# AdaLN, attention and a routed FFN: router logits taken from a wider output product, with no transpose of x1

### Which function is being tuned?

```python
# B, T, D = 16, 512, 256; 8 experts, top 2, capacity 1024 rows per expert and choice
def attn(x):
    q, k, v = split(x @ Wqkv + bqkv)
    q, k = q / norm(q), k / norm(k)
    kv = sum(k * v, over tokens)
    return (q * kv) @ Wout + bout
sa, ca, ga, sb, cb, gb = split(silu(c) @ wmod)       # one row of 256 each per batch
ga, gb = sign(ga) * max(abs(ga), 0.25), sign(gb) * max(abs(gb), 0.25)
h  = layernorm(x) * (1 + ca) + sa
x1 = x + ga * attn(h)
h2 = layernorm(x1) * (1 + cb) + sb
scores = softmax(h2 @ router_w)                      # logits: 8 per token
w, e = top_k(scores, 2)
out = x1 + gb * (sum over both choices of w * gelu(h2 @ w1[e]) @ w2[e] + bias)   # rows over capacity give 0
```

### What does the change do?

It computes the logits without x1 in turned form. With R the router's columns of a batch, from which their mean over the 256 features is now taken in the setup, x1 R is the sum of three parts. The first is the attention output times R: the product `Wout * ga` times R is formed once for all batches in the setup (Wout is transposed there, four 128x128 blocks), and per batch it rides as eight more columns of the output product (`DE` = 264 in place of 256). The second is the normed x, which was already transposed for the first stage, times R, scaled by the deviation `dev1`; ScalarE copies that transpose (`x_kept`) and TensorE multiplies it (`x_logits`). The third is `bout * ga` times R, a constant row. Each output tile now has a PSUM bank of its own, used in turn by two, so that tile j waits for x1 of tile j-2, and VectorE takes tile by tile (`attended`). The lists of stages of ScalarE, TensorE and VectorE have a new order.

```diff
     router_sb2 = sb("router_sb2", [P, C, B, E])
-    router_sums = sb("router_sums", [P, 2, B, E])
+    router_gates = sb("router_gates", [P, C, B, E])
+    router_bias = sb("router_bias", [P, C, B, E])
+    router_sums = sb("router_sums", [P, 3, B, E])
+    gate_cols = sb("gate_cols", [P, 2 * C, B])
+    wout_T = sb("wout_T", [P, C, D])
+    router_out = sb("router_out", [P, C, B, E])
...
-    wo_hi = sb("wo_hi", [P, C, D], F32R)
-    wo_lo = sb("wo_lo", [P, C, D], F32R)
+    wo_g = sb("wo_g", [P, C, DE])
+    wo_hi = sb("wo_hi", [P, C, DE], F32R)
+    wo_lo = sb("wo_lo", [P, C, DE], F32R)
...
+    xnT = [wmod_sb[:, :, 0:T], wmod_sb[:, :, 2 * D:2 * D + T]]
+    dev1 = sb("dev1", [P, XDEEP, J])
+    x_part = sb("x_part", [P, J, E])
...
-    ps_o = ps_qo[:, :, :].rearrange("p a (b d) -> p (a b) d", d=D)
+    ps_o = ps_qo[:, :, 0:DE]
...
+            act.activation(dev1[:, m % XDEEP], ln1[:, :], ACT.Exp, scale=0.5)
             act.activation(rs1[:, :], ln1[:, :], ACT.Exp, scale=-0.5).then_inc(s["rs1_ready"], 1)
 
...
-        def x1_turned(m, i, par):
-            act.wait_ge(s["x1T_done"], m + 1)
-            after(act, "log_done", m)
-            act.activation(x1T[:, :, :], ps_T[:, :, :], ACT.Copy).then_inc(s["x1T_ready"], 1)
+        def x_kept(m, i, par):
+            act.wait_ge(s["xT_ready"], m + 1)
+            act.wait_ge(s["hlo_ready"], m + 1)
+            if m == 1:
+                act.wait_ge(s["rmod_ready"], 1)
+            after(act, "xlog_done", m - 1)
+            act.activation(xnT[m % 2], ps_T[:, :, :], ACT.Copy).then_inc(s["xnT_ready"], 1)
+
+        def first_kept(m, i, par):
+            if m != 1:
+                x_kept(m, i, par)
+
+        def second_kept(m, i, par):
+            if m == 0:
+                x_kept(1, 0, 1)
+
+        def wout_turned(m, i, par):
+            if m == 0:
+                act.wait_ge(s["gcols_done"], 1)
+                act.activation(wout_T[:, :, :], ps_s[:, :].rearrange("p (c d) -> p c d", c=C),
+                               ACT.Copy).then_inc(s["woutT_ready"], 1)
 
...
         pipeline(act, [(modulated, 2), (k_tile(0), 1), (norm2(0), -1), (k_tile(1), 1), (norm2(1), -1),
-                       (k_tile(2), 1), (deviation1, 3), (norm2(2), -1), (k_tile(3), 1), (norm2(3), -1), (k_length, 1),
-                       (second_modulated, 1), (share_parts, -1), (q_length, 0), (norm1, 3), (x1_turned, 0),
-                       (deviation2, 0), (q_parts, 1), (out_weights, 1)])
+                       (k_tile(2), 1), (norm2(2), -1), (k_tile(3), 1), (k_length, 1), (second_modulated, 1),
+                       (wout_turned, 1), (deviation1, 3), (share_parts, -1), (norm2(3), -1), (q_length, 0), (norm1, 3),
+                       (first_kept, 2), (second_kept, 1), (deviation2, 0), (q_parts, 1), (out_weights, 1)])
 
...
@@ -586,11 +617,21 @@
                 pe.wait_ge(s["bq_ready"], 1)
                 mod_columns(3, 4)
                 mod_columns(4, 3).then_inc(s["rmod_ready"], 1)
+                pe.wait_ge(s["gates_ready"], 1)
+                pe.wait_ge(small_in, 48)
+                for a, g in enumerate((GA, GABOUT)):
+                    for c in range(C):
+                        at = 160 + (a * C + c) * B
+                        pe.transpose(ps_m[:, at:at + B], gate_rows[:, g, c * P:(c + 1) * P], ident[0:B, 0:B])
+                for c in range(C):
+                    for f in range(C):
+                        last = pe.transpose(ps_s[:, c * D + f * P:c * D + (f + 1) * P],
+                                            wout_sb[:, f, c * P:(c + 1) * P], ident[:, :])
+                last.then_inc(s["gcols_done"], 1)
 
...
+        def router_weights(m, i, par):
+            if m == 0:
+                pe.wait_ge(s["router_steps"], RPARTS)
+                pe.wait_ge(s["woutT_ready"], 1)
+                for f in range(C):
+                    for c in range(C):
+                        pe.matmul(ps_s[:, f * B * E:(f + 1) * B * E], wout_T[:, c, f * P:(f + 1) * P],
+                                  router_gates[:, c].rearrange("p b e -> p (b e)"),
+                                  start=(c == 0), stop=(c == C - 1))
+                for c in range(C):
+                    last = pe.matmul(ps_s[:, 2 * B * E:3 * B * E], ones_f[:, :],
+                                     router_bias[:, c].rearrange("p b e -> p (b e)"),
+                                     start=(c == 0), stop=(c == C - 1))
+                last.then_inc(s["rout_done"], 1)
+
...
             pe.wait_ge(s["qsq_ready"], m + 1)
-            after(pe, "slog_ready", m)
...
                 tok = slice(j * P, (j + 1) * P)
+                to = ps_o[:, j % 2]
                 for c in range(C):
-                    pe.matmul(ps_o[:, j], q_hi[:, c, tok], wo_hi[:, c], start=(c == 0), stop=False)
-                    pe.matmul(ps_o[:, j], q_hi[:, c, tok], wo_lo[:, c], start=False, stop=False)
-                    last = pe.matmul(ps_o[:, j], q_lo[:, c, tok], wo_hi[:, c], start=False, stop=(c == C - 1))
-            last.then_inc(s["o_done"], 1)
-
-        def x1_turn(m, i, par):
-            pe.wait_ge(s["x1_ready"], m + 1)
-            after(pe, "hhi_ready", m + 3)
-            after(pe, "hlo_ready", m + 3)
+                    pe.matmul(to, q_hi[:, c, tok], wo_hi[:, c], start=(c == 0), stop=False)
+                    pe.matmul(to, q_hi[:, c, tok], wo_lo[:, c], start=False, stop=False)
+                    last = pe.matmul(to, q_lo[:, c, tok], wo_hi[:, c], start=False, stop=(c == C - 1))
+                last.then_inc(s["o_tiles"], 1)
+
+        def route(m, i, par):
+            if m > 1:
+                x_logits(m)
+
+        def first_routes(m, i, par):
+            if m == 0:
+                x_logits(0)
+                x_logits(1)
+
+        def x_logits(m):
+            pe.wait_ge(s["xnT_ready"], m + 1)
+            after(pe, "qln_ready", m - 1)
+            after(pe, "xpart_ready", m)
+            if m == 0:
+                pe.wait_ge(s["rout_ready"], 1)
             for j in range(J):
                 for c in range(C):
-                    last = pe.transpose(ps_T[:, c, j * P:(j + 1) * P], x1[:, j, c * P:(c + 1) * P], ident[:, :])
-            last.then_inc(s["x1T_done"], 1)
...
-        pipeline(pe, [(x_turned, 2), (kv_tiles, 1), (second_turned, 1), (router_columns, 1), (ranks, -1),
-                      (router_sums_of, 0), (q_lengths, 0), (output, 0), (kv_sums, 1),
-                      (x1_turn, 0), (q_product, 1), (route, 0)], (-1, row_products), (-1, setup_waits))
+        pipeline(pe, [(x_turned, 2), (kv_tiles, 1), (second_turned, 1), (router_columns, 1), (router_sums_of, 1),
+                      (ranks, -1), (first_routes, 0), (q_lengths, 0), (output, 0), (kv_sums, 1),
+                      (router_weights, 1), (q_product, 1), (route, 2)], (-1, row_products), (-1, setup_waits))
...
+                sums = ps_m[:, 256:256 + 2 * B * E].rearrange("p (a b e) -> p a b e", a=2, b=B)
+                dve.tensor_copy(router_sums[:, 0:2], sums).then_inc(s["rsums_out"], 1)
+                dve.wait_ge(s["rsums_out"], 1)
+                for c in range(C):
+                    last = dve.scalar_tensor_tensor(router_cb[:, c], router_sums[:, 0], -1.0 / D, router_cb[:, c],
+                                                    ALU.mult, ALU.add)
+                last.then_inc(s["router_steps"], 1)
+                dve.wait_ge(s["router_steps"], CENTRED)
+                for c in range(C):
+                    for part, at in ((router_gates, c), (router_bias, C + c)):
+                        last = dve.tensor_tensor(part[:, c], gate_cols[:, at].unsqueeze(2).broadcast_to([P, B, E]),
+                                                 router_cb[:, c], ALU.mult)
+                last.then_inc(s["router_steps"], 1)
...
             dve.wait_ge(s["kvc_ready"], m + 1)
             after(dve, "wohi_ready", m)
             after(dve, "wolo_ready", m)
+            dve.tensor_tensor(wo_g[:, :, D:DE], router_out[:, :, m],
+                              kv_cols[:, :].unsqueeze(2).broadcast_to([P, C, E]), ALU.mult)
             for c in range(C):
-                last = dve.scalar_tensor_tensor(wo_g[:, c], wout_sb[:, c], kv_cols[:, c:c + 1],
+                last = dve.scalar_tensor_tensor(wo_g[:, c, 0:D], wout_sb[:, c], kv_cols[:, c:c + 1],
                                                 gates[:, m % GDEEP, GA - CB], ALU.mult, ALU.mult)
             last.then_inc(s["wog_ready"], 1)
...
             after(dve, "xn2_ready", m)
-            after(dve, "x1T_done", m)
-            for j in range(J):
-                last = dve.scalar_tensor_tensor(x1[:, j], ps_o[:, j], rq[:, j:j + 1], xt[:, m % XDEEP, j],
-                                                ALU.mult, ALU.add)
-            last.then_inc(s["x1_ready"], 1)
+            dve.wait_ge(s["xlog_ready"], m + 1)
+            after(dve, "slog_ready", m)
+            for j in range(J):
+                dve.wait_ge(s["o_tiles"], J * m + j + 1)
```

(103 more changed lines are left out.)

74 lines of the change are left out of this document (30 added, 44 removed).

### What does the profiler show before the change?

The page is one execution under the profiler, slowest core; times in us unless marked ns, Lnnn a source line. Parts: engine busy times, 40 slices in busy tenths (PEclk is TensorE's granted clock), DMA queues, the critical chain, the costliest instruction groups (busy, mean ns, idle before and its releaser), DMA issues.

```text
span 1162.6 us, 19266 instructions
## 1 busy us (share of the span) xinstructions
PE 1101.0 (95%) x7158; PEld 982.3 (84%) x7158; DVE 614.9 (53%) x1519; ACT 557.7 (48%) x901; POOL 623.6 (54%) x661
## 2 busy tenths in 40 slices
PE   6899999999995399999999999999999999999995
PEld 4788888888885389999999999999999999999995
DVE  7478888887876244345434444434444533444332
ACT  4567676776743264345334434434444434533430
POOL 1015354553546723746648557566574574755744
PEclk9999999999995599999999999999999999999998
DMA  8996757767674713324323323432432432322311
GB/s 310 356 315 184 191 165 157 199 152 175 203 147 123 218 51 132 105 86 133 120 80 127 133 78 99 163 101 77 153 119 74 154 100 88 105 78 78 104 56 68
DMA packets 55581, 161.53 MB, mean 139 GB/s; under 512 B 11317, under 2 KB 19976, under 8 KB 53440
## 3 DMA queue, kind: packets, MB, share of 16 engines
q0 software_dynamic: 29184, 83.40, 26.1%
q1 hardware_dynamic: 26304, 76.91, 19.1%
HBM read 101.61 MB, written 67.83 MB: 146 GB/s over the span
## 4 chain that ended last, share of the span: by engine, by line
PE 87%; DVE 8%; issue 2%; DMA 1%; ACT 1%; POOL 0%; SPq 0%; DVEq 0%; POOLq 0%
PE ps_y L1291 11%; PE ps_y L1293 10%; PE ps_y L1292 10%; PE ps_h L1277 10%; PE ps_h L1279 10%; PE ps_h L1278 10%; PE ps_s L673 3%; PE ps_s L705 2%; PE ps_x L1263 2%; DVE x L922 2%; PE ps_kv L630 2%; PE ps_qo L686 2%; PE ps_T L697 2%; PE ps_kv L632 1%; PE ps_kv L631 1%
## 5 line engine op out<-in xcount | busy, mean ns | idle before, releaser
L1333 DVE TENSOR_TENSOR g_lo<-g,g_hi 128x1024 fp32r<-128x1024 f32 x128 | 157.0, 1227 | 412.0 <-ACT g_hi L1238 412.0
L1234 ACT ACTIVATE g<-ps_h 128x1024 f32<-128x1024 f32 x128 | 131.2, 1025 | 414.9 <-PE ps_h L1279 414.9
L1291 PE MATMUL ps_y<-w_hi,g_hi 128*128 128x256 f32 x1024 | 291.8, 285 | 0.7 <-issue 0.7
L1293 PE MATMUL ps_y<-w_hi,g_lo 128*128 128x256 f32 x1024 | 288.7, 282 | 0.0
L1292 PE MATMUL ps_y<-w_lo,g_hi 128*128 128x256 f32 x1024 | 288.1, 281 | 0.0
L1188 POOL DMA_INDIRECT out_dram<-y,ids x128 | 136.6, 1067 | 208.8 <-DVE y L1351 175.0
L382 POOL DMA_INDIRECT expert_in<-h,row x128 | 135.4, 1058 | 162.3 <-DVE h L962 87.7
L1277 PE MATMUL ps_h<-xT_hi,w_hi 128*128 128x512 f32 x512 | 203.4, 397 | 2.5 <-DVE xT_lo L1315 2.5
L1279 PE MATMUL ps_h<-xT_hi,w_lo 128*128 128x512 f32 x512 | 202.9, 396 | 0.0
L1278 PE MATMUL ps_h<-xT_lo,w_hi 128*128 128x512 f32 x512 | 202.3, 395 | 0.0
L1291 PEld LDWEIGHTS ps_y<-w_hi,g_hi 128*128 128x128 f32 x1024 | 193.0, 188 | 4.9 <-issue 0.8
(11 more groups left out here) (174 smaller groups left out, 1685.6 us busy)
## 6 DMA issues: line engine op xcount, KB each, us to landing
expert_in<-zeros SPq DMA_DIRECT2D x16, 1040.0 KB, 16.9
xin<-expert_in SPq DMA_DIRECT2D x32, 520.0 KB, 3.6
w_raw<-in_L_ffn_w SPq DMA_DIRECT2D x16, 1024.0 KB, 6.4
xt<-in_L_attn_x SPq DMA_DIRECT2D x16, 512.0 KB, 6.8
xt<-gates_dram POOLq DMA_DIRECT2D x16, 512.0 KB, 9.5
out_dram<-x SPq DMA_DIRECT2D x16, 512.0 KB, 5.0
out_dram<-gates_dram POOLq DMA_DIRECT2D x16, 512.0 KB, 7.6
gates<-gates_dram SPq DMA_DIRECT2D x16, 384.0 KB, 6.4
```

The costliest lines, as they stand in the source:

```text
L1291: pe.matmul(to, g_hi[:, par, f, rows], w2_hi[:, w, f], start=(f == 0), stop=False)
L1293: last = pe.matmul(to, g_lo[:, par, f, rows], w2_hi[:, w, f], start=False, stop=(f == FC - 1))
L1333: dve.tensor_tensor(g_lo[:, m % 2, 2 * q:2 * q + 2], g[:, q % 2], g_hi[:, m % 2, 2 * q:2 * q + 2].bitcast(F32), ALU.subtract).then_inc(glo ...
```

### How long did it take before?

| | before |
|---|---|
| time, median of 3 | 1172.44 us |
| the profiled execution's own time | 1164.34 us |
| its span in the trace | 1162.6 us |
| granted TensorE clock, mean | 0.972 |
| TensorE busy | 1101.0 us (95%) |
| VectorE busy | 614.9 us (53%) |
| ScalarE busy | 557.7 us (48%) |
| chain that ended last | PE 87%, DVE 8%, issue 2% |

### What was expected?

TensorE was taken to bound the first part, the experts' part keeping its length. The terms 17.6 + 1.8 + 3 + 4 - 1.5 (eight added columns) - 4 - 3 gave 18 us less, near 1154 us, range 1146 to 1166 us.

### Faster or slower?

Change in run time: +0.81%.

The changed kernel takes 1176.58 us (median of 6 runs, 1175.83 to 1179.49) against 1170.61 us for the kernel before in the same runs. The ratio is 1.0081, with a 95% interval of 1.0056 to 1.0107: it is slower by about 9.5 us, where about 18 us of gain were forecast. The two medians alone are 6.0 us apart. The changed kernel ran in the first set alone, so a difference between it and a later kernel carries the intervals of both ratios, together about 4 us up or down.

What follows compares the result with a forecast made beforehand.

Steps and rivals of the forecast that it cites:

- what sets the pace: First part: TensorE sets the pace, busy for 98% of such stretches, VectorE for 80 to 85%; a round is 20.65 us.
- shorter waits for kv: First part, TensorE's waits for kv from VectorE, 7.4 us in all: may shrink with the new order, 3 us gained.
- the sum of work fits on VectorE: First part: VectorE gains nearly 1 us a batch, busy for some 17.8 of 19.3 us; fits, but closely.
- 3 us for VectorE's lateness: First part, output product: output tiles 2 and 3 now wait for VectorE, a loss of 3 us.
- The rival named as strongest: Output product: VectorE late every round, TensorE stands over 1.5 us a batch; costs 24 us, 1176 us; no separate chance given.
- the first term: First part, TensorE: eight transposes of x1 removed, about 1.1 us a batch over 16 batches, 17.6 us gained.
- The 1.8 us for the wait ahead of them: First part, TensorE: the wait for x1 ahead of its transposes goes, 1.8 of 3.9 us idle gained.
- The start: 4 us forecast: Setup: some twenty more TensorE instructions and several round trips with VectorE and ScalarE, a loss of 4 us.
- The end: 4 us of gain forecast: End of first part: last logits stand only behind the second norm's statistics, not transpose, copy and 16 slow matmuls; 4 us gained.

### Why was the prediction wrong?

The forecast was 1154 us, faster, with 1146 to 1166 us as its range; the kernel takes 1176.58 us and is slower than the one before by 0.81% (0.56 to 1.07%).

**Main cause.** The rounds of the first part became only 2 us shorter in all, in place of some 18 us, because the new order of VectorE puts the statistics of a later batch (1.40 us, and 0.37 us for their means) ahead of q_lo, the low part of q that the output product needs. TensorE waits 0.34 to 0.41 us for it in 11 of the 15 rounds, and in eight rounds, seven of them with such a wait, its clock falls to 1.2 GHz for 3.4 us, about when the output product begins. A round takes 19.6 to 20.0 us with the wait alone and 20.7 to 21.2 us with a fall, where the kernel before took 20.65 us with no fall. With the same work in another order, q_lo ahead of the statistics, the waits for q_lo and the falls were gone, a round took 19.1 to 19.5 us, the fifteen rounds 287.6 us in place of 303.5 us, and the kernel took 0.9972 of the time of the kernel before in place of 1.0081: 12.8 us less. With three quarters of the statistics left out in place of moved, it took 0.9924. By the ratio the forecast was missed by some 27 us (18 us of gain forecast, 9.5 us lost); the order explains about half. In the pair of profiled executions the miss is about 29.5 us: 16 us in the rounds, 7 us at the start and 6.5 us at the end.

**Right: what sets the pace.** TensorE does, and taking the eight transposes of x1 off it saves 0.85 us a round. The forecast took 3 us off for shorter waits for kv. Between 60 and 345 us these waits fell from 2.8 to 0.5 us, and the kv product with them from 7.38 to 6.89 us a round, which is more than forecast. That the sum of work fits on VectorE was right too: in the reordered kernel it was busy for 28.15 of 30 us, and TensorE waited for it at the bank turn alone (0.08 us a round and once 0.46 us) and once for kv (0.49 us).

**The step that failed: 3 us for VectorE's lateness.** The prediction looked for it only at output tiles 2 and 3, which wait for the x1 of tiles 0 and 1. There it was right in kind and half the size: the output product grew from 2.96 to 3.35 us a round, some 6 us in all, most of it at this bank turn. But the order was read only for how full VectorE is, not for what stands ahead of the operands of the next product, and the new wait for q_lo was missed; with the falls of the clock it is worth the 16 us above. The rival named as strongest, TensorE held up for over 1.5 us in each output product by a late VectorE, gave 1176 us and the right engine. That it met the measured time is luck: the wait stood elsewhere, the rounds lost some 5 us less than it says, some 9 of their 16 us came from the clock (eight falls, 1.1 us each), and the start and the end, which it left as forecast, made up the rest.

**The step that was not there: the clock.** No term allowed for a fall of the clock in the rounds. Besides, the first term, 17.6 us for the transposes, was too large: it takes the 1.1 us for which a group of them lasts, but the next product begins 0.85 us after the first of them, which is 13.6 us in all. The 1.8 us for the wait ahead of them was a single one, at batch 15; in the rounds that wait is 0.14 us. With only the transposes and the copy taken out of the kernel before, all else in place, the gain was 6.4 us. Rounds of 19.9 us were reached there as well, but six falls of the clock came, behind waits of 0.23 us for x1, and such a round took 21.4 to 21.5 us. The Trainium skill, page "TensorE: Matmul & The Clock Gate", section "A second HAM failure mode: psum-queue depth-cycling", tells of a bf16 kernel whose short, frequent standstills between groups of matmuls made the clock swing between its two levels. These traces agree in that: standstills of 0.23 to 0.41 us stood ahead of all falls but one of the steady rounds, and with the waits for q_lo gone there were none.

**The start: 4 us forecast, 11 us in the traces.** The first x1 is whole at 69.0 us in place of 57.9 us. With the setup of the eight columns left out it was 65.8 us, and the kernel 2 us faster, within the intervals; with 24 of the 32 router products that now stand ahead of the first output product left out, 66.1 us, without a gain in the timed runs. The setup was priced about right; that two batches' router products are brought forward was not counted. They take 5.3 us with their waits, and the length product and the output product behind them run at half clock: 3.40 and 5.4 us, against 1.70 and 3.0 us before. How much of this the low clock causes by itself was not tried.

**The end: 4 us of gain forecast, 2.5 us of loss in the traces.** The step was that the last logits set the end. What sets it is GpSimd, which scatters the last two batches one after the other, 10 to 14 us each, and can begin when h2 of batch 14 is there. That is at 366.4 us in the kernel before and at 378.1 us in the changed one. In both, VectorE takes the output tiles of batch 15 first, but in the changed kernel it also has the rows, the weights and the scaling of batch 14 still to do behind them, so h2 comes 5.6 us behind the last x1 in place of 3.0 us. With these stages put ahead of the output tiles in VectorE's last round alone, the scatters began at 372.56 us in place of 378.95 us and the kernel took 6.2 us less, at an unchanged last x1. From the first of these scatters to the end of the span there were 795.3 to 795.4 us in all three kernels.

### What carries over to other kernels?

When an engine's fixed list is rearranged, look for each matmul group at what its last operand now stands behind; work that has a round to spare (statistics of a later batch) belongs behind what the next product waits for, however full the engine is. When work is taken off the bounding engine, the time may come back as short waits, and on TensorE such a wait can cost over a microsecond more through the clock (here 1.1 us behind waits of 0.34 to 0.41 us, 1.5 us behind waits of 0.23 us): compare the granted clock by stretches before the busy shares. At the end of a pipelined part, find the engine with the longest remaining queue and what starts it.

### What did the hardware show that was not expected?

In the steady rounds of the changed kernel TensorE was busy for 97 to 99% of the time (29.59 of 30 us from 150 us on), and yet with seven of 11 standstills of 0.34 to 0.41 us, one a round, there came 3.4 us at 1.2 GHz; the matmuls of 264 columns then followed each other by 0.22 us instead of 0.12 us, and the round 1.1 us more. In the three kernels that kept this order of q_lo (with the last round, the setup or the first router products changed) 23 more falls came in the rounds, each within 0.7 us of the start of an output product that had waited. Not every wait brings a fall: the round of the changed kernel that waited 0.40 us until 208.89 us had none, and the waits of 0.23 us for kv in the kernel before never had one between 60 and 345 us. Nor does the length of the wait decide alone: in the reordered kernel TensorE waited 0.46 us for an x1 inside the output product until 86.33 us and 0.49 us for kv until 329.16 us, and the clock stayed at 2.4 GHz. What decides between them was not found.
